# Attention and mixture of experts in one kernel: maxima bank 6 ahead of the scores of u = 1, weight preparation on two engines, the last step's end by halves

### Which function is being tuned?

```python
x = layernorm(x + attention(x))      # x: 8 x 256 x 128 floats; 16 heads of 8; causal, with a slope on the key's position
x = layernorm(x + ffn(x))

def ffn(x):                          # 2 rounds j
    xf = x
    for j in range(2):
        gate = xf @ router_W[j] + router_b[j]                 # 6 experts, the best 2 by gate + gate_bias[j]
        weights = softmax(where(selected, gate, -inf))
        h = xf @ Wup[e] + bup[e];  h = silu(h @ Wg[e] + bg[e]) * h;  eo[e] = h @ Wdown[e] + bdown[e]
        s = the same with 2 shared experts, summed
        y = xf + sum_e weights[e] * eo[e] + s
        xf = y * rsqrt(mean(y * y) + 1e-6) * norm_w[j]
    return xf
```

### What was edited?

- In TensorE's `batch`, the matmuls of maxima bank 6 stand ahead of the scores for the exponentials of u = 1; they stood behind them.
- Three of the five instructions that prepare the router weights and the down biases go from VectorE, where they stood between batches 3 and 4, to ScalarE behind its last copy of batch 3; the other two stay on VectorE, behind its batches 4 and 5.
- In the last step of the feed-forward part the finishing of the steps before it is placed otherwise among the units: on GpSimd the reciprocal roots one unit later, on ScalarE the squares one unit later, on VectorE residual, statistics and moments of the step before two units later, and its normalisation behind the halves' first sums. TensorE's down product of expert 5 goes from unit 7 to the end, where it is done by halves with those of the shared units.

```diff
@@ -629,9 +629,9 @@
 
                         wait_from_1(pool, hid_done, N * s + unit_of(s, e) - 1)
                     pool.tensor_tensor(silu_w[e % 2][:], silu[e % 2][:], wb_sb[s % 2][:, e, :], ALU.mult).then_inc(silu_w_done, 1)
-                    if e == 0 and s > 1 and steps[s - 2][1] == C - 1:
+                    if e == (1 if is_last(s) else 0) and s > 1 and steps[s - 2][1] == C - 1:
                         rstd_end(steps[s - 2][0])
-                    if e == 2 and s:
+                    if e == (3 if is_last(s) else 2) and s:
                         rms(s - 1)
                     if e == E - 1 and is_last(s):
                         rstd_end(NG - 2)
@@ -746,6 +746,11 @@
                 if not last:
                     copy_m(b + 1)
                 copy_av(b, p, 2)
+                if b == B // 2 - 1:
+                    act.wait_ge(fw_in, 16 * FW_REST)
+                    act.copy(rout_parts[:, :, 0:E], rout_w[:]).then_inc(rw_split, 1)
+                    act.copy(down_b_hi[:], down_b[:]).then_inc(rw_split, 1)
+                    act.activation(down_b_lo[:], down_b[:], ACT.Copy, scale=part_signs[:, 1:2]).then_inc(rw_split, 1)
 
             def copy_onT(b):
                 wait_from_1(act, onT_done, b + 1)
@@ -803,7 +808,7 @@
                         high_part(s + 2)
                     if s == 0 and u == 1:
                         router_tanh(1)
-                    if u == (2 if s + 1 == len(steps) else 3) and s:
+                    if u == 3 and s:
                         mean_square(s - 1)
                     if u == 4 and s + 1 < len(steps):
                         weights_t(s + 1)
@@ -1049,16 +1054,14 @@
             batch(1, 1, False)
             for b in range(2, B // 2):
                 batch(b, 2, False)
-            dve.wait_ge(fw_in, 16 * FW_REST)
-            dve.tensor_copy(rout_parts[:, :, 0:E], rout_w[:]).then_inc(rw_split, 1)
-            dve.tensor_copy(down_b_hi[:], down_b[:]).then_inc(rw_split, 1)
-            dve.tensor_scalar(down_b_lo[:], down_b[:], part_signs[:, 1:2], None, ALU.mult).then_inc(rw_split, 1)
-            dve.wait_ge(rw_split, 3)
-            dve.tensor_tensor(rout_parts[:, :, E:2 * E], rout_w[:], rout_parts[:, :, 0:E].bitcast(F32), ALU.subtract).then_inc(rw_split, 1)
-            dve.scalar_tensor_tensor(out=down_b_parts[:], in0=down_b_hi[:].bitcast(F32), scalar=part_signs[:, 0:1], in1=down_b_lo[:],
-                                     op0=ALU.mult, op1=ALU.add).then_inc(rw_split, 1)
             for b in range(B // 2, B - 1):
                 batch(b, 2, False)
+                if b == B // 2:
+                    dve.wait_ge(rw_split, 3)
+                    dve.tensor_tensor(rout_parts[:, :, E:2 * E], rout_w[:], rout_parts[:, :, 0:E].bitcast(F32), ALU.subtract).then_inc(rw_split, 1)
+                if b == B // 2 + 1:
+                    dve.scalar_tensor_tensor(out=down_b_parts[:], in0=down_b_hi[:].bitcast(F32), scalar=part_signs[:, 0:1], in1=down_b_lo[:],
+                                             op0=ALU.mult, op1=ALU.add).then_inc(rw_split, 1)
             batch(B - 1, 2, True)
 
             def hid_w_free(s, e):
@@ -1114,12 +1117,14 @@
                     last = dve.scalar_tensor_tensor(out=x_end[q][:, t, :], in0=y_end[q][:, t, :], scalar=rms_inv[:, t:t + 1], in1=x1[:, g * GT + t, :], op0=ALU.mult, op1=ALU.add)
                 last.then_inc(xend_done, 1)
 
-            def end_moments(g, q):
+            def end_stats(g, q):
                 wait_from_1(dve, xend_done, g + 1)
                 for t in range(GT):
                     last = dve.bn_stats(stats2[:, t, :], x_end[q][:, t, :])
                 last.then_inc(bn2_done, 1)
                 dve.wait_ge(cast_done, 2)
+
+            def end_moments(g, q):
                 wait_from_1(dve, bn2_done, g + 1)
                 for t in range(GT):
                     last = dve.bn_aggr(mv2[:, t, :], stats2[:, t, :])
@@ -1149,6 +1154,7 @@
                     if u == 6:
                         end_residual(s, g, q)
                     if u == 7:
+                        end_stats(g, q)
                         end_moments(g, q)
 
             def end(s):
@@ -1170,9 +1176,11 @@
                         route(s + 2, steps[s + 2][1], (0,) if u == 4 else (1, 2))
                     if s + 1 == len(steps):
 
-                        behind(s - 1, {1: 2, 2: 3, 3: 6, 4: 7}.get(u, 0))
+                        behind(s - 1, {1: 2, 2: 3, 5: 6}.get(u, 0))
+                        if u == 5:
+                            end_stats(NG - 2, (s - 1) % 2)
                         if u == 6:
-                            end(s - 1)
+                            end_moments(NG - 2, (s - 1) % 2)
                     elif s:
                         behind(s - 1, u)
                     if u == 2 and s > 1:
@@ -1185,6 +1193,7 @@
                 dve.tensor_tensor(y_sum[q][:, tiles, :], half_bank[half].rearrange("p (t d) -> p t d", t=GT)[:, tiles, :], y_out[g][:, tiles, :], ALU.add).then_inc(half_sum, 1)
                 dve.wait_ge(half_sum, half + 1)
                 dve.tensor_tensor(y_end[q][:, tiles, :], y_sum[q][:, tiles, :], norm_all[:, C - 1, :].rearrange("p (o d) -> p o d", o=1).broadcast_to((P, TB, D)), ALU.mult).then_inc(half_scaled, 1)
+            end(len(steps) - 2)
             for half, tiles in enumerate(halves):
                 dve.wait_ge(half_scaled, half + 1)
                 dve.wait_ge(half_rms, half + 1)
@@ -1425,9 +1434,8 @@
                 scores_for_exp(b, 0)
                 if last:
                     keep_warm(WARM_LAST, ident_bf[:], 1)
-                maxima(4, 5)
+                maxima(4, 5, 6)
                 scores_for_exp(b, 1)
-                maxima(6)
                 if last:
                     pe.wait_ge(rw_split, 5)
                     gates(0)
@@ -1549,7 +1557,7 @@
 
                             wait_from_1(pe, ysum_done, s)
                             down(s, q, w_t[q], down_b_parts[:], True, False, range(TB, GT))
-                        for e in {3: (0,), 4: (1,), 5: (2, 3), 6: (4,), 7: (5,)}[u]:
+                        for e in {3: (0,), 4: (1,), 5: (2, 3), 6: (4,), 7: ()}[u]:
                             down_expert(s, e)
                     elif u == 3:
                         pe.wait_ge(hsum_done, s + 1)
@@ -1564,11 +1572,14 @@
                         if s + 2 < len(steps):
                             gates(s + 2)
             end_step = len(steps) - 1
-            wait_from_1(pe, hid_done, N * end_step + E + 1)
-            down(end_step, 1, hid_s[0], down_w[:, E, :], False, False)
-            wait_from_1(pe, hid_done, N * end_step + E + 2)
             for half in range(2):
-                down(end_step, 1, hid_s[1], down_w[:, E, :], False, True, range(TB * half, TB * half + TB)).then_inc(half_down, 1)
+                tiles = range(TB * half, TB * half + TB)
+                wait_from_1(pe, hid_done, N * end_step + E)
+                down(end_step, 1, hid_w[(E - 1) % NHID], down_w[:, E - 1, :], False, False, tiles)
+                wait_from_1(pe, hid_done, N * end_step + E + 1)
+                down(end_step, 1, hid_s[0], down_w[:, E, :], False, False, tiles)
+                wait_from_1(pe, hid_done, N * end_step + E + 2)
+                down(end_step, 1, hid_s[1], down_w[:, E, :], False, True, tiles).then_inc(half_down, 1)
 
 
 _INS = ['L0_attn_x', 'L0_attn_Wq', 'L0_attn_bq', 'L0_attn_Wk', 'L0_attn_Wv', 'L0_attn_Wo', 'L0_attn_bo',
```

### Where does the old version spend its time?

How to read it: one execution, slowest core, us unless ns; L and a number is a source line. 1 busy time by engine, 2 the same in 40 slices (tenths; PEclk the granted TensorE clock), 3 DMA queues, 4 the chain that set the end, 5 groups by cost and what they waited for, 6 DMA issues and landing times.

```text
span 318.1 us, 6494 instructions
## 1 busy us (share of the span) xinstructions
PE 294.5 (93%) x2184; PEld 236.2 (74%) x2184; DVE 239.3 (75%) x728; ACT 146.8 (46%) x297; POOL 168.2 (53%) x250
## 2 busy tenths in 40 slices
PE   6989899899999999998899999999999999999970
PEld 3867566676767667676788888888888888877860
DVE  3599877999899888769575495674947769657685
ACT  3633275555646555676443533445244452351420
POOL 4970064954635554662641744727448273586624
PEclk9999999999999999999999999999999999999996
DMA  6766585031422200002341060320504105052111
GB/s 191 235 207 230 184 329 175 3 112 56 107 63 59 83 23 7 5 2 82 121 144 57 2 200 0 123 79 2 201 0 151 51 10 193 0 164 71 33 33 33
DMA packets 27541, 30.38 MB, mean 95 GB/s; under 512 B 3026, under 2 KB 18998, under 8 KB 27510
## 3 DMA queue, kind: packets, MB, share of 16 engines
q1 hardware_dynamic: 27012, 29.75, 29.5%
q10 hardware_dynamic: 498, 0.23, 0.3%
HBM read 22.27 MB, written 7.50 MB: 94 GB/s over the span
## 4 chain that ended last, share of the span: by engine, by line
PE 61%; DVE 17%; issue 9%; POOL 5%; ACT 4%; DMA 1%; POOLq 0%; ACTq 0%; DVEq 0%
PE banks L1358 21%; PE banks L1405 12%; PE banks L1288 5%; PE banks L1297 4%; POOL silu_w L631 4%; PE banks L1317 3%; DVE banks L885 3%; ACT probs L690 3%; PE banks L1286 2%; PE banks L1341 2%; PE banks L1301 2%; PE banks L1243 1%; PE banks L1257 1%; PE banks L1321 1%; DVE causal_keys L865 1%
## 5 line engine op out<-in xcount | busy, mean ns | idle before, releaser
L1358 PE MATMUL banks<-f_hi,up_gate 128*128 128x512 f32 x256 | 97.3, 418 | 2.0 <-DVE hid_w L1083 1.1
L631 POOL TENSOR_TENSOR silu_w<-silu,wb_sb 128x512 f32<-128x512 f32 x48 | 62.5, 1318 | 20.7 <-ACT silu L785 15.7
L785 ACT ACTIVATE silu<-banks,gate_b 128x512 f32<-128x512 f32 x64 | 43.6, 684 | 44.5 <-PE banks L1358 32.6
L1083 DVE SCALAR_TENSOR_TENSOR hid_w<-banks,b_cols,silu_w 128x512 f32<-128x512 f32 x48 | 35.8, 746 | 36.8 <-POOL silu_w L631 34.7
L690 ACT ACTIVATE probs<-banks 128x1024 f32<-128x1024 f32 x64 | 48.4, 808 | 29.3 <-PE banks L1297 29.3
L1358 PEld LDWEIGHTS banks<-f_hi,up_gate 128*128 128x128 f32 x256 | 48.3, 189 | 13.3 <-DVE hid_w L1083 3.8
L885 DVE CUSTOM_DVE_ANT_0 banks<-banks,causal_keys 128x256 f32<-128x256 f32 x128 | 51.0, 451 | 4.0 <-PE banks L1288 3.9
L1405 PEld LDWEIGHTS banks<-down_w,hid_w 128*128 128x128 f32 x384 | 50.1, 191 | 3.9
L1405 PE MATMUL banks<-down_w,hid_w 128*128 128x128 f32 x384 | 50.5, 275 | 0.0
L1358 PE MATMUL banks<-f_lo,up_gate 128*128 128x512 f32 x128 | 50.2, 392 | 0.0
L560 POOL TENSOR_TENSOR step<-step 1x1 f32<-1x1 f32 x64 | 11.8, 185 | 62.1 <-ACT probs L690 62.0
(11 more groups left out here) (181 smaller groups left out, 505.7 us busy)
## 6 DMA issues: line engine op xcount, KB each, us to landing
wb_sb<-w_rows SPq DMA_DIRECT2D x48, 256.0 KB, 4.2
q_st<-qk_rows SPq DMA_DIRECT2D x8, 384.0 KB
k_st<-qk_rows SPq DMA_DIRECT2D x32, 96.0 KB
x_sb<-in_L_attn_x_dram SPq DMA_DIRECT2D x4, 256.0 KB, 3.9
qk_rows<-qk_parts SPq DMA_DIRECT2D x2, 512.0 KB, 3.1
qk_rows<-qk_parts SPq DMA_DIRECT2D x1, 1024.0 KB, 4.7
qk_rows<-xb_sb SPq DMA_DIRECT2D x1, 1024.0 KB, 4.7
qk_rows<-x SPq DMA_DIRECT2D x1, 1024.0 KB, 6.4
```

The costliest lines, as they stand in the source:

```text
L631: pool.tensor_tensor(silu_w[e % 2][:], silu[e % 2][:], wb_sb[s % 2][:, e, :], ALU.mult).then_inc(silu_w_done, 1)
L785: act.activation(silu[u % 2][:], gate_bank[u % 2], ACT.Silu, bias=gate_b[:, e:e + 1]).then_inc(silu_done, 1)
L1083: dve.scalar_tensor_tensor(out=dst[:], in0=up_bank[u % 2], scalar=up_b, in1=factor[:], op0=ALU.add, op1=ALU.mult).then_inc(hid_done, 1)
L1358: last = pe.matmul(bank, w, f[s % NF][:], start=(k == 0), stop=(k == 2))
```

### How fast was the old version?

| | us |
|---|---|
| median of 3 runs | 320.34 (320.22 to 321.1) |
| profiled execution | 320.29 |
| its span | 318.1 |
| TensorE busy | 294.5 (93%) |
| VectorE busy | 239.3 (75%) |
| GpSimd busy | 168.2 (53%) |
| ScalarE busy | 146.8 (46%) |

### What was predicted before the run?

Attention was taken as bound by TensorE, weight preparation by VectorE between two batches, the last step by a chain through GpSimd. Savings 1.2 + 0.4 + 1.7 = 3.3 us off 320.3 gave 317.0 us, range 315.4 to 319.1.

### What happened to the run time?

The edit hardly moved the run time (-0.46%).

| | us |
|---|---|
| before, median of 22 runs | 321.25 (320.22 to 323.18) |
| after, median of 22 runs | 319.73 (318.65 to 321.78) |
| ratio, with 95% interval | 0.9954 (0.9941 to 0.9968) |
| profiled execution after, its span | 319.77, 318.1 |
| mean granted clock, before and after | 0.992, 0.980 |

The kernel is about 1.5 us faster; 3.3 us were forecast. The two profiled spans are equal, 318.1 us, and that is the reading to start from: gains and one large loss stand in the same trace.

The account below looks back on a forecast made before the run.

Parts of the forecast that it names:

- the hole: Attention, TensorE: 1.9 us of waiting for exponentials ahead of the next u's scores, in seven pieces of at most 0.3 us.
- The sentence on how the time could come out slower: Later scores delay exponentials and selections in every batch; moved normalisation and group 2's store sit on the tail: about 321.5 us.
- Bank 6 ahead of the scores of u = 1: Attention, TensorE: bank 6's matmuls fill the wait for exponentials, saving about 0.2 us in each of six batches, 1.2 us.
- The move of the weight preparation: Between two attention batches: moving most to idle ScalarE returns nearly all of 0.62 us; remaining VectorE pieces may cost 0.2; counted 0.4.
- The last step: End of the feed-forward part: reordering and the end by halves together save 1.7 us, the step about 1.3 and the tail 0.4.
- waits of TensorE: Last step, before the last unit: TensorE regains perhaps 1 us of its waits; the step's share was then given as about 1.3.
- a chain through GpSimd: Last step: GpSimd idles 2.88 us for variance, 1.55 for squares while silu products could run; TensorE then idles 0.77 us.
- the end by halves: Last step's tail: first sum starts about 0.9 us earlier, most of it eaten by the normalisation; the tail's end moves by 0.4.
- The normalisation in the tail: Last step: group 2's final normalisation, 0.68 us, now stands in the tail and eats most of the 0.9 us.

### Why the prediction gave twice the gain that came

**The main cause.** The change is worth 6.5 us where nothing collides (320.12 us against 313.58 us, kernel before and whole change, both with GpSimd's four bias additions, which stand in attention's batch 1, spread over batches 1 to 4). In the kernel as changed, a collision between VectorE and GpSimd in batch 1 takes most of it back: with the additions spread the changed kernel takes 313.58 us, and without that 319.73. Batch 1 takes 19.44 us there and 13.24 us without the collision. VectorE's two small split instructions, which split the row maxima for TensorE to transpose, take 0.18 and 0.19 us elsewhere and lasted 2.48 and 1.73 us there, because GpSimd's queue in that batch is packed from the first selection (the causal mask) to the fourth bias addition. TensorE waited 3.93 us for the split, and the granted clock of the next 5.6 us was 0.52, nearly all of it at the lower level. The kernel before has a mild form of this in the same place: 1.12 us for the first instruction, a wait of 1.02 us, no fall of the clock.

**How the bank's move set it off.** From GpSimd's first instruction of batch 1 to the split it is 7.47 us before the change (52.48 to 59.95) and 7.04 after (53.03 to 60.07): with the shorter batch the split comes 0.43 us sooner in GpSimd's run, and no longer during the third bias addition but during the selection ahead of it. Two runs show that this shift decides. With bank 6 alone put back the distance is 7.47 us again (53.65 to 61.12), the split is held 1.12 us, and the kernel takes 317.74 us, less than the whole change. And in the kernel before, 0.49 us of unused work put into GpSimd's queue of batch 1 gives 2.54 and 1.73 us for the split and 4.9 us more for the kernel (326.02 against 321.11 us).

The Trainium skill, page SBUF — State Buffer, section Who interferes with whom, states that VectorE and GpSimd share a pair of ports as an exclusive lock, taken by a copy or cast in a two-port mode and, for reads, by an operation with two SBUF inputs, and that the second to come is blocked until the first finishes. That agrees with the kernel before, where the split's cast ended at 61.07 and the addition at 61.02; no trace here shows which mode the cast ran in. After the change the measurement differs: the first split instruction was held through five GpSimd instructions, the running one included, and not through one.

**Where the prediction went wrong.** It forecast 317.0 us, 3.3 off the 320.3 of three runs; measured were 319.73 and, in 22 runs of the kernel before, 321.25, so 1.5 of the 3.3 us came. The step that failed is that TensorE "has the same work in all, so the saving is the hole less whatever the later scores lose". It followed the bank's move on TensorE alone, and did not ask what VectorE would meet when it reached the split 0.43 us sooner relative to GpSimd. The sum has no term for that: batch 1 took 19.44 us instead of the 14.72 of the kernel before, 4.7 us longer, where a shorter batch was forecast. The warning stood in the trace: the same instruction took 1.12 us in batch 1 and 0.18 in the other seven. The sentence on how the time could come out slower named later selections in every batch and a longer tail; neither is what happened, the loss is in one batch.

**The terms, each by itself:**
- Bank 6 ahead of the scores of u = 1 was forecast at 0.2 us a batch, 1.2 in all. A batch fell from 13.67 to 13.23 us, 0.44, and over the attention about 2.4. The mechanism was right and the hole was misread: the wait column gave 0.30 us, but from the pair of matmuls ahead of the scores to the scores themselves it was 0.98 us from start to start in the kernel before (121.55 to 122.53), and the same pair takes 0.52 in the changed kernel (84.78 to 85.30), where it is followed without a wait. The profile's ends of matmuls are modelled; the Trainium skill, page Perfetto Trace Analysis, section Tensor Engine Instruction, calls the end an estimate too, and these 0.16 us more agree with it.
- The move of the weight preparation was forecast at 0.4 us. The batch that held it took 14.27 us without the change and 13.21 with it (both with the additions spread), 1.06, of which 0.44 is the bank's; the rest is 0.62. The two batches that got the VectorE pieces that are left gained 0.06 and 0.17 less than the others, 0.2 together. The term was right, in both its parts.
- The last step was forecast at 1.7 us; put back alone, in the changed kernel with the additions spread, it costs 2.7 us (316.30 against 313.58). Nearly all of it is waits of TensorE, which were forecast at 1 us and then counted as 1.3, with no reason given for the 0.3. They are 2.5: the last matmul of the final gate and up products starts at 305.98 before and 306.00 after, though the step began 2.57 us later. Here too the wait column was too small: it showed 0.35, 0.41 and 0.77 us, 1.5 in all. The forecast saw a chain through GpSimd. The longest of the three waits was for VectorE, which first did the statistics of the step before (302.55 to 304.69), although GpSimd had finished its last product at 301.29. The runs undo the new orders of all four engines together, so the share of each is not shown.
- Of this step, the end by halves was forecast at 0.4 us and gave 0.1. The first sum was to come 0.9 us earlier and came 0.4 earlier, since TensorE then waits for the last hidden tile (0.81 us from group to group, where 0.44 is usual). The normalisation in the tail cost 0.4 us, against 0.5 forecast. From that last matmul to the start of the last normalisation it is 9.51 us before and 9.44 after.

Added up from the traces, the attention is 2.8 us shorter (from its first product with v to that of the last batch 96.15 and 93.37 us, both with the additions spread) and the last step 2.7, some 5.5 us in all. The medians gave 6.5, which is uncertain by about 1 us. In these two traces another 0.76 us lies ahead of the attention's first product (41.81 and 41.05); the four kernels with bank 6 in its old place do the same work up to there and reach it at 40.83 to 41.81 us, so it is not put down to the change.

So two of three terms were too small, by factors of 2.0 and 1.6, and a loss that took most of the gain back was not in the sum at all. That the kernel still came out faster is luck: the collision costs 5.0 us more than the mild hold of the kernel before (6.15 us against 1.1, each read by spreading the additions), more than the whole 3.3 us that were forecast, and only the gains that had been underrated kept the sign.

### What carries over to other kernels?

Where an instruction takes several times its usual length in one place, find what it is blocked by before anything near it is moved: its cost can jump with a shift of half a microsecond, and the packed queue of an engine that is off the chain is then what to spread out. Take the hole that a moved matmul may fill from start-to-start times beside an undisturbed copy of the same sequence, not from the idle column alone. When a change brings less than forecast, look for a gain and a loss in the same trace: two equal spans hid some 5 us each way here, a longer batch 1 against shorter other batches and a shorter last step.

### What did the runs show of the hardware?

- A small VectorE cast on SBUF tiles that came while a GpSimd selection ran was not let in at the end of that selection, nor at the end of the next addition; it ended 2.48 us after its start, when five GpSimd instructions had run. The same phase made in another way gave 2.54 us. When it came during the 1.26 us addition, it ended with that addition, 1.12 us after its start in each of two kernels. Why it is let in at the end of that addition in one phase and not in the other stays open; no run here varied it further.
- TensorE's granted clock fell to its lower level in waits of 3.93 and 3.99 us and not in one of 1.02 us. In the changed kernel it fell while TensorE still waited: it was 0.97 from 62 to 63 us and 0.50 from 63 to 64, and the wait ended at 64.38. The products with v took 1.08 us at the lower level and 0.64 at the higher, and of the 6.2 us that the collision cost about 2.1 are from the clock: from the first product behind the wait to the next batch's first one it is 9.11 us (64.92 to 74.03) against 6.97 (60.53 to 67.50, with the additions spread).
